# Splitting h for the second matmul: from tile 10 on in PSUM by TensorE and ScalarE, with two output banks

**Trace summary.** One profiled execution on the slowest core, in us unless ns is written; L12 is line 12 of the kernel. 1 busy time (PEld: TensorE's weight loads), 2 busy tenths in 40 slices (PEclk: granted clock), 3 DMA queues, 4 the chain that ended last, 5 costly groups with the idle time before them and its releaser, 6 DMA issues.

```text
span 1279.7 us, 17975 instructions
## 1 busy us (share of the span) xinstructions
PE 1106.0 (86%) x5942; PEld 498.4 (39%) x5942; DVE 948.5 (74%) x2302; ACT 773.1 (60%) x1123; POOL 361.7 (28%) x379
## 2 busy tenths in 40 slices
PE   0787999987778789999999799999799799998776
PEld 0333555544434333332244233332244355554433
DVE  5788898989963797876344888782227889899995
ACT  5368888986312536657715356568246878888631
POOL 2101244444452143100220450002100123344445
PEclk9999999998887989999999899999899899999888
DMA  9200000000010122110000321100000000000000
GB/s 370 75 1 1 2 1 2 1 1 1 1 34 21 45 63 51 46 39 2 1 12 10 79 55 41 37 34 2 1 1 1 1 1 17 18 18 17 18 18 33
DMA packets 22286, 37.44 MB, mean 29 GB/s; under 512 B 5398, under 2 KB 7833, under 8 KB 21532
## 3 DMA queue, kind: packets, MB, share of 16 engines
q1 hardware_dynamic: 21404, 34.54, 8.6%
q0 software_dynamic: 768, 1.57, 0.5%
HBM read 19.17 MB, written 4.21 MB: 18 GB/s over the span
## 4 chain that ended last, share of the span: by engine, by line
PE 59%; DVE 22%; issue 7%; POOL 4%; SPq 3%; ACT 3%; DMA 1%; POOLq 0%; DVEq 0%; ACTq 0%
PE oP L513 12%; PE zP L480 11%; PE xP L623 5%; PE oP L623 5%; PE zP L607 4%; PE zP L551 4%; PE hP L588 3%; PE hP L500 3%; DVE arena L1154 3%; PE hP L648 2%; DVE m L1162 2%; PE zP L648 2%; DVE arena L1102 2%; POOL ln L899 2%; DVE scored L1348 2%
## 5 line engine op out<-in xcount | busy, mean ns | idle before, releaser
L742 ACT ACTIVATE arena<-arena,X 128x2048 int8<-128x2048 f32 x148 | 295.6, 2004 | 4.1 <-DVE X L1134 4.0
L797 ACT ACTIVATE arena<-zP,asc 128x512 f32<-128x512 f32 (+3 forms) x384 | 200.9, 583 | 112.0 <-PE zP L611 79.6
L513 PE MATMUL oP<-T,arena 128*128 128x512 f16 x1024 | 263.0, 404 | 3.2 <-DVE arena L1247 3.1
L480 PE MATMUL zP<-T,arena 128*128 128x512 f16 x1024 | 251.4, 390 | 5.4 <-DVE arena L1094 5.2
L480 PEld LDWEIGHTS zP<-T,arena 128*128 128x128 f16 x1024 | 102.6, 101 | 131.0 <-issue 15.2
L723 ACT ACTIVATE arena<-hP,sc 128x512 f16<-128x512 f32 x128 | 88.3, 690 | 102.5 <-PE hP L500 102.5
L713 ACT ACTIVATE arena<-zP,sc 128x512 f32<-128x512 f32 x128 | 87.8, 688 | 102.0 <-PE zP L485 102.0
L513 PEld LDWEIGHTS oP<-T,arena 128*128 128x128 f16 x1024 | 104.1, 103 | 113.1 <-issue 27.4
L607 PE MATMUL zP<-arena 98*128 98x512 f16 (+3 forms) x384 | 111.7, 337 | 3.1 <-DMA arena<-arena 2.2
L1102 DVE SCALAR_TENSOR_TENSOR arena<-hP,sc,arena 128x512 f16<-128x512 f32 x128 | 95.5, 746 | 13.9 <-ACT arena L723 12.3
L1370 DVE RECIPROCAL arena<-arena 128x128 f32<-128x128 f32 x64 | 57.1, 926 | 61.7 <-ACT arena L810 61.7
(11 more groups left out here) (179 smaller groups left out, 1758.2 us busy)
## 6 DMA issues: line engine op xcount, KB each, us to landing
arena<-arena SPq DMA_DIRECT2D x168, 64.0 KB, 2.0
arena<-in_w_synT SPq DMA_DIRECT2D x4, 1024.0 KB, 8.2
arena<-in_w_outT SPq DMA_DIRECT2D x4, 1024.0 KB, 14.8
out_dram<-x_sb SPq DMA_DIRECT2D x16, 256.0 KB, 2.0
x_sb<-in_x SPq DMA_DIRECT2D x3, 1024.0 KB, 14.0
arena<-in_w_o SPq DMA_DIRECT2D x2, 1024.0 KB, 5.1
arena<-arena POOLq DMA_DIRECT2D x24, 64.0 KB, 1.9
arena<-in_b_syn SPq DMA_DIRECT2D x1, 1024.0 KB, 12.5
```

The source lines that it names most:

```text
L480: pe.matmul(zP[:, c * CW:(c + 1) * CW], part[:, g % 2, k, :], T1[:, k, c * CW:(c + 1) * CW], start=(n == 0 and k == 0), stop=False)
L513: mm = pe.matmul(oP[:, :], part[:, k, :], T2[:, k, :], start=(c == 0 and n == 0 and k == 0), stop=False)
L742: act.activation(junk[:, counted[0] % 2, :], Z[:, g % ZR, :], ACT.Sign, bias=X[:, 2, k:k + 1], accum_out=S[:, k:k + 1]).then_inc(sm["cnt"], 1)
L797: act.activation(PT[:, m // 4 % 2, h, q0:512], colP[m % 3][:, q0:512], ACT.Exp, scale=asc[:, g, 10:11]).then_inc(sm["exp_done"], 1)
```

**Starting point.**

- time, median of 3 (lowest, highest): 1278.7 us (1278.57, 1279.32)
- the profiled execution: its own time, its span: 1281.48 us, 1279.7 us
- PE busy: 1106.0 us (86%)
- DVE busy: 948.5 us (74%)
- ACT busy: 773.1 us (60%)
- POOL busy: 361.7 us (28%)
- mean granted TensorE clock: 0.94
- chain that ended last: PE 59%, DVE 22%, issue 7%, POOL 4%, SPq 3%, ACT 3%

**Reference program.**

```python
def ffn(x):                        # x is (2048, 512), already normalised
    z = x @ ternary_quant(W_syn).T + b_syn         # (2048, 2048)
    k = 204                                        # the top tenth of 2048
    thresh = top_k(z, k)[:, -1:]                   # per token
    hidden = where(z >= thresh, relu(z), 0.0)
    out = hidden @ ternary_quant(W_out).T + b_out  # (2048, 512)
    return layernorm(x + out, gamma, beta)
x = x + 0.5 * ffn(norm(x))
x = x + attention(norm(x))
x = x + 0.5 * ffn(norm(x))
```

**Change tried.** From tile 10 on (lo_here false) the rest of h is made in another way. The transposes of a chunk leave its PSUM bank open (stop=False); once ScalarE has written the high part, TensorE multiplies it by minus the identity into the same bank (h_less_hi), and ScalarE copies what is left to fp16 (h_rest). For that h has to be in its fp16 units already when it is turned, so the scale SH goes into evac's scale (ZSC), for all tiles, and z_units computes it before the first slot; h_hi and h_lo have no scale any more. From tile 10 to 14 ScalarE does the second normalisation as one activation with a bias that GpSimd prepares. mm2 of tiles 11, 13 and 15 writes to the first bank of zP in place of oP. From slot 18 on ScalarE goes through its work in the order of drain_slot, and TensorE does ok_rows after mm2. The diff, without the lists of names:

```diff
@@ -260,7 +261,7 @@
                  "h_set hT_ps hT_hi hT_lo mm2 out_ps y_set stats2 rstd2 yn_set x_new out_done "
-                 "consts2 ch_dve ch_act ch_pool phase "
+                 "consts2 bsyn_in hT_sub hT_lo2 ch_dve ch_act ch_pool phase "
                  "aw_in al_in ab_in a_stats a_rstd a_xn a_turn a_xT p_ps p_out p_max q_max q_scale split_hi split_lo wo_in bo_in "
@@ -369,6 +370,27 @@
+        LO_FROM, Y_FROM = 10, 10
+        def lo_here(i):
+            return i < LO_FROM
+        def lo_done(f, i, c):
+            others = 4 * (f * (NT - LO_FROM) + max(0, i - LO_FROM))
+            if lo_here(i):
+                return sm["hT_lo"], 4 * (f * NT + i) + c + 1 - others
+            return sm["hT_lo2"], others + c + 1
+        def yn_here(i):
+            return not Y_FROM <= i < NT - 1
+        def out_bank(i):
+            return zP[:, 0:D] if i > LO_FROM and i % 2 else oP[:, :]
         def updates(f, s):
@@ -383,7 +405,7 @@
             for v, d in ((b_syn, bsyn), (gamma, gam), (beta, bet)):
-                eng.dma_start(d[:, :], v.partition_broadcast(P)).then_inc(sm["vec_in"], 16)
+                eng.dma_start(d[:, :], v.partition_broadcast(P)).then_inc(sm["bsyn_in" if v is b_syn else "vec_in"], 16)
             w2v = w_outT.rearrange("(k p) o -> p k o", p=P)
@@ -494,27 +516,46 @@
                 if q >= 2:
-                    pe.wait_ge(sm["hT_lo"], q - 1)
+                    pe.wait_ge(*lo_done((q - 2) // (4 * NT), (q - 2) // 4 % NT, q % 4 - 2 if c > 1 else c + 2))
                 for k in range(4):
                     n0 = c * CW + k * P
-                    mm = pe.transpose(hP[:, c % 2, k * P:(k + 1) * P], Z[:, g % ZR, n0:n0 + P], identf[:, :])
+                    o, z = hP[:, c % 2, k * P:(k + 1) * P], Z[:, g % ZR, n0:n0 + P]
+                    if lo_here(i):
+                        mm = pe.transpose(o, z, identf[:, :])
+                    else:
+                        mm = pe.matmul(o, z, identf[:, :], is_transpose=True, start=(k == 0), stop=False,
+                                       skip_group_check=True)
                 mm.then_inc(sm["hT_ps"], 1)
+            def h_less_hi(f, i, c):
+                g = f * NT + i
+                if lo_here(i):
+                    return
+                pe.wait_ge(sm["hT_hi"], 4 * g + c + 1)
+                pe.wait_ge(sm["masks"], 1)
+                pe.matmul(hP[:, c % 2, :], minus[:, :], hThi[:, 4 * c:4 * c + 4, :].rearrange("p k t -> p (k t)"),
+                          start=False, stop=True, skip_group_check=True).then_inc(sm["hT_sub"], 1)
             def mm2(f, i, c):
                 g = f * NT + i
-                pe.wait_ge(sm["hT_lo"], 4 * g + c + 1)
+                pe.wait_ge(*lo_done(f, i, c))
+                o = out_bank(i)
                 if c == 0:
...
                     pe.wait_ge(sm["sum_read"], 3)
-                    if g:
+                    if i > LO_FROM:
+                        pe.wait_ge(sm["z_evac"], 4 * NT * (f + 1))
+                        pe.wait_ge(sm["y_set"], g - 1)
+                    elif g:
                         pe.wait_ge(sm["y_set"], g)
...
                     for k in range(4 * c, 4 * c + 4):
-                        mm = pe.matmul(oP[:, :], part[:, k, :], T2[:, k, :],
+                        mm = pe.matmul(o, part[:, k, :], T2[:, k, :],
                                        start=(c == 0 and n == 0 and k == 0), stop=False)
...
                     pe.wait_ge(sm["orow_in"], 16)
-                    mm = pe.matmul(oP[:, :], bones[:, :], brow[:, N:N + D], start=False, stop=True)
+                    mm = pe.matmul(o, bones[:, :], brow[:, N:N + D], start=False, stop=True)
                 mm.then_inc(sm["mm2"], 1)
@@ -653,7 +694,8 @@
                         do(mm1, f, s, 1, c)
-                        if c == 2:
+                        late_ok = s >= S_OUT + LO_FROM
+                        if c == 2 and not late_ok:
                             do(ok_rows, f, s, S_SEL)
@@ -662,6 +704,9 @@
                             do(mm2, f, s, S_OUT, c - 2)
+                        if c == 2 and late_ok:
+                            do(ok_rows, f, s, S_SEL)
+                        do(h_less_hi, f, s, S_OUT, c)
                     for i in out_tiles(f, s):
@@ -711,17 +756,32 @@
                 act.activation(Z[:, g % ZR, c * CW:(c + 1) * CW], zP[:, c * CW:(c + 1) * CW], ACT.Copy,
-                               scale=SC1).then_inc(sm["z_evac"], 1)
+                               scale=ZSC).then_inc(sm["z_evac"], 1)
...
                     act.wait_ge(sm["mm2"], 4 * (g - 1) + c + 1)
-                else:
-                    act.wait_ge(sm["scales_set"], 2)
-                act.activation(hThi[:, 4 * c:4 * c + 4, :].rearrange("p k t -> p (k t)"), hP[:, c % 2, :], ACT.Copy,
-                               scale=SH).then_inc(sm["hT_hi"], 1)
+                act.activation(hThi[:, 4 * c:4 * c + 4, :].rearrange("p k t -> p (k t)"), hP[:, c % 2, :], ACT.Copy)\
+                    .then_inc(sm["hT_hi"], 1)
+            def h_rest(f, i, c):
+                if lo_here(i):
+                    return
+                done, value = lo_done(f, i, c)
+                act.wait_ge(sm["hT_sub"], value)
+                act.activation(hTlo[:, 4 * c:4 * c + 4, :].rearrange("p k t -> p (k t)"), hP[:, c % 2, :], ACT.Copy)\
+                    .then_inc(done, 1)
+            def normal2(f, i):
+                g = f * NT + i
+                if yn_here(i):
+                    return
+                act.wait_ge(sm["rstd2"], g + 1)
+                act.wait_ge(sm["x_new"], g - 1)
+                act.activation(yt[:, g % 2, :], y[:, g % 2, :], ACT.Identity, scale=ln2[:, g % 2, 3:4],
+                               bias=ln2[:, g % 2, 2:3]).then_inc(sm["yn_set"], 1)
@@ -816,9 +876,29 @@
+            def drain_slot(f, s):
+                do(h_rest, f, s, S_OUT + 1, 3)
+                do(h_hi, f, s, S_OUT, 0)
+                do(normal2, f, s, S_FIN + 1)
+                count(f, s, 4)
+                do(h_rest, f, s, S_OUT, 0)
+                do(h_hi, f, s, S_OUT, 1)
+                count(f, s, 3)
+                do(h_rest, f, s, S_OUT, 1)
+                do(h_hi, f, s, S_OUT, 2)
+                count(f, s, 2)
+                do(h_rest, f, s, S_OUT, 2)
+                do(h_hi, f, s, S_OUT, 3)
+                count(f, s, 1)
+                count(f, s, 0)
             for f in range(NF):
                 for s in slots:
+                    if s >= S_OUT + LO_FROM:
+                        if s == S_OUT + LO_FROM:
+                            do(h_hi, f, s, S_OUT + 1, 3)
+                        drain_slot(f, s)
+                        continue
                     do(evac, f, s, 2, 3)
@@ -873,6 +953,7 @@
             link(pool.tensor_scalar(identm[:, :], identf[:, :], MASK, None, ALU.mult))
+            link(pool.tensor_scalar(minus[:, :], identf[:, :], -1.0, None, ALU.mult))
             link(pool.memset(causal[:, :], 0.0))
@@ -897,8 +978,14 @@
                 link(pool.tensor_scalar(ln2[:, g % 2, 2:3], ln2[:, g % 2, 1:2], EPS, None, ALU.add))
-                pool.tensor_tensor(ln2[:, g % 2, 3:4], ln2[:, g % 2, 2:3], nhalf[:, :], ALU.pow)\
-                    .then_inc(sm["rstd2"], 1)
+                rstd = pool.tensor_tensor(ln2[:, g % 2, 3:4], ln2[:, g % 2, 2:3], nhalf[:, :], ALU.pow)
+                if yn_here(i):
+                    rstd.then_inc(sm["rstd2"], 1)
+                else:
+                    link(rstd)
+                    link(pool.tensor_tensor(ln2[:, g % 2, 2:3], ln2[:, g % 2, 0:1], ln2[:, g % 2, 3:4], ALU.mult))
+                    pool.tensor_scalar(ln2[:, g % 2, 2:3], ln2[:, g % 2, 2:3], -1.0, None, ALU.mult)\
+                        .then_inc(sm["rstd2"], 1)
@@ -1021,12 +1108,9 @@
-            def hidden_scales():
-                scale_of(1, S2)
-                link(dve.tensor_scalar(S2, S2, 1e-15, None, ALU.max))
-                dve.wait_ge(sm["consts_set"], 16)
-                dve.wait_ge(sm["vec_in"], 48)
+            def z_units():
+                dve.wait_ge(sm["bsyn_in"], 16)
                 link(dve.tensor_reduce(sc[:, 17:18], bsyn[:, :], AX.X, ALU.max, apply_absolute_value=True))
@@ -1034,6 +1118,13 @@
                 link(dve.tensor_scalar(SH, sc[:, 20:21], HTOP, None, ALU.mult))
+                dve.tensor_tensor(ZSC, SC1, SH, ALU.mult).then_inc(sm["scales_set"], 1)
+            def hidden_scales():
+                scale_of(1, S2)
+                link(dve.tensor_scalar(S2, S2, 1e-15, None, ALU.max))
+                dve.wait_ge(sm["consts_set"], 16)
+                dve.wait_ge(sm["vec_in"], 32)
                 dve.scalar_tensor_tensor(SC2, S2, 1.0 / HTOP, sc[:, 19:20], ALU.mult, ALU.mult)\
@@ -1052,6 +1143,8 @@
                 dve.wait_ge(sm["scales_set"], 4)
+                link(dve.tensor_tensor(SIG, SIG, SH, ALU.mult))
+                link(dve.tensor_tensor(sc[:, 21:22], sc[:, 21:22], SH, ALU.mult))
```

(20 more changed lines are left out.)

**Outcome.** The edit saved 1.1% of the run time.

The changed kernel takes 1264.4 us (median of 4, 1262.9 to 1264.8), the kernel before 1278.8 us beside it: a ratio of 0.9887 with a 95% interval of 0.9867 to 0.9907. It is faster by 14.4 us, clear of noise, where 24.7 had been forecast, and it lies 0.4 us above the range. That is 1.1%. Its 0.93 for "faster" is borne out as a difference clear of noise; if less than 2% counts as the same, the outcome is "same", to which it gave 0.03, and its own 1254 us (1.9%) would have been "same" too.

What follows compares the result with a forecast made beforehand. From tile 10 on VectorE's loop was taken to bound each slot at 15.02 us; gains of 1 + 4 x 3.0 = 13 us per pass, over two passes, gave 1278.7 - 26, about 1253, with a little lost 1254 us, range 1248 to 1264.

Steps and rivals of the forecast that it cites:

- faster: Outcome for the whole kernel's time, given 0.93, with 1254 us predicted.
- same: Outcome of an unchanged time for the whole kernel, given 0.03.
- The relief of VectorE: Slots from tile 10 on: four splits and one normalisation leave VectorE's loop, 15.02 us becoming about 11.7, 12.0 with waits.
- the first such slot gains 1 us: First slot without first matmuls: ScalarE's counts and copies near 14 us, so it gains only 1 us.
- 12.0 with new small waits: Slots from tile 10 on: VectorE's loop falls from 15.02 us to about 11.7, or 12.0 including new small waits.
- The second slot was put at 12 us: Second slot without first matmuls: three counts on ScalarE, its work about 12 us.
- Two passes have the same loop: Both passes over the tiles: the gain of 13 us per pass comes twice.
- The last tiles: nothing net: End of the pass, set by TensorE: a 0.7 us wait for the residual goes, four subtractions come, no net change.
- The subtractions: TensorE from tile 10 on: four more operations of 512 columns, under 0.24 us each, still fitting at full clock.
- 26 us expected in the slots: Slots without first matmuls in both passes: 1 + 4 x 3.0 = 13 us gained per pass, taken off 1278.7.
- the rival mechanism: Before second matmuls: 2 us counts and half-clock TensorE stretch the TensorE-ScalarE circle to 15.5 us a slot, about 1283; slower 0.04.

**Why the forecast had the direction right and the gain too large.**

A slot here is the stretch between two starts of keep_top, VectorE's zeroing of what lies under the threshold. In the last five of each block, the drain slots, no first matmuls are left. A count is a pass of ScalarE over 128x2048 for the threshold search, and the flag is VectorE's one-column result of that search, which TensorE sums and VectorE reads back before the next keep_top.

**The relief of VectorE is the gain, and its size came out right, in part by luck.** The forecast said that each drain slot is a loop on VectorE of 15.02 us, and that without four splits and one normalisation it takes 12.0. In the first block the slots from the third on take 12.06, 12.04 and 12.33 us. With both jobs given back to VectorE for all tiles they took 14.9 and the kernel 1276.1 us, so 11.7 of the 14.4 us come from this relief and what goes with it. The forecast's 12.0 was 11.7 and 0.3 for small waits that it did not name; the measured slot holds a collision of 0.9 us (below), and with that removed it took 11.40 and 11.41 us. So the loop without it was 0.3 us shorter than forecast and the new waits 0.3 to 0.4 us longer, and the two errors offset each other. The normalisation alone is worth 1.35 us a slot, not its 0.46 us of VectorE's time: VectorE waited 0.81 us for GpSimd's power as well. With it alone put back the good slots took 13.42 us and the kernel 1269.4 us.

**The step that failed: "the first such slot gains 1 us", bound by four counts on ScalarE.** It lost 2.6 and 3.4 us (17.65 and 18.38 us, from 15.02 and 15.03). ScalarE did not set it: VectorE, whose loop makes the slot, shows no wait for a count in the drain slots. Two parts of the change meet there. The flag matmul now stands behind the matmuls of the next tile, which is harmless only when these never wait for VectorE; and the second bank is used from tile 11 on, so tile 10's matmuls wait until VectorE has read tile 9's sum. VectorE waited 3.97 us for the flag (final block). This is the main cause of the missing gain: with tile 10 on the second bank too, the slot took 14.03 and 14.60 us and the kernel 1256.2 us, 8.2 us less of the 10.3 that were missing. These 14 us are the forecast's own number, but by luck: with the bank's wait gone VectorE still shows no wait for a count. The slot was 2.0 us longer than a good one by two splits of tile 9 (0.69 and 0.60 us), the normalisation of tile 8 (0.46) and a 0.22 us gap. These jobs leave VectorE from tile 10 on, so the slot of tile 10's second matmul still has those of the tiles before, and the forecast had taken them off. Moving the flag forward in that slot alone gave only 2.4 us (1262.0), because the last count and with it the next update stood behind the same matmuls: VectorE then waited 1.71 us for that count. And with one bank for all tiles every drain slot became like this one, 16.2 us in the mean, and the kernel 1292.0 us, slower than before. The forecast mentioned the two banks only for the end; in fact without the second bank the change is a loss.

**"12.0 with new small waits" left out a collision that costs 0.9 us a slot, 0.4 more than its forerunner did before.** GpSimd's three operations on the output start when `below` ends. Before, a split stood between `below` and MAX8, and they ended with a 16-element operation of VectorE, which took 0.72 us beside them and takes 0.17 now. The kernel before:

```profile
1218.34 1.26 POOL L910 TENSOR_TENSOR x_sb<-x_sb,arena 128x512 f32<-128x512 f32 x1
1218.91 0.72 DVE L1163 SCALAR_TENSOR_TENSOR e<-e,m 128x16 f32<-128x16 f32 x1
```

With the split gone MAX8 ends earlier, and GpSimd's last addition (1.27 us) covers the flag operation, of one column: 0.92 to 1.16 us in the ten drain slots, where it takes 0.22 in every other slot. Holding the addition back until the flag is set made it 0.22 us again, and the kernel took 1252.8 us, 11.6 less; 3.5 of these lie in the two first drain slots, more than the collision itself, since eight matmuls of TensorE took 1.89 and 3.32 us there in place of 3.25 and 3.57. The Trainium skill, "SBUF — State Buffer", section "Who interferes with whom", states the rule: "A DVE instruction with two SBUF inputs contends with a GpSimd instruction that reads SBUF". The flag operation has two such inputs, and the trace agrees, with 1.14 us against 0.22. Even an operation of one column is held until the other engine's ends: in the final block the addition ends at 1209.73 us and the flag operation at 1209.75.

**The second slot was put at 12 us and took 13.43 and 13.97.** Tile 9's normalisation is still on VectorE there, with its wait of 0.81 us for GpSimd. The forecast had counted ScalarE's load for that slot and missed that this job, done one slot after the splits, leaves VectorE one slot later than they do.

**"Two passes have the same loop" held for the order, not for the last 0.5 us.** In the final block the good slots take 12.6 us, 0.57 more than in the first. All of it lies between two steps of VectorE at the end of the slot, the statistics of the output and their aggregation, between which VectorE reads the flag and does not branch off: 0.77 us against 0.21. The kernel before had 0.21 there in both blocks. Why the same code takes longer at its second place in the program was not settled.

**"The last tiles: nothing net" was too careful.** The ends gave 1.8 and 2.0 us. In the chain that ended last, TensorE has seven blocks of eight second matmuls left after the last keep_top in the kernel before, and six in the one after, since it no longer lags a block behind. The subtractions cost 0.22 us each in that chain, as forecast.

In sum: 26 us expected in the slots, less 8.0 for the first, 3.0 for the second and 2.2 for the other six, plus 3.8 at the ends, is 16.6 us, against 17.0 between the two profiled executions and 14.4 between the medians.

**TensorE at half clock, the rival mechanism, stayed small.** TensorE's second and third visits to each chunk did not stretch the slot: the granted clock was 1.00 in the good slots (0.84 in the same slots before), and TensorE was busy for 10.5 of 12.6 us. Only in the first drain slot, after 3.16 and 3.50 us of idleness, did eight matmuls take 3.25 and 3.57 us, where eight take 1.89 at full clock. They stood ahead of the flag, so there the half clock made up 1.4 and 1.7 us of the loss that the bank began.

**What to carry to other kernels.**

When an engine's queue is reordered so that a small result stands behind larger work, check in the first and the last slot of the new order that nothing in that work waits for the engine that needs the result; here one tile on the wrong bank cost 8 us. When work leaves a loop, everything that was timed by it moves closer together: look for the neighbours it had kept apart, above all VectorE and GpSimd operations that read SBUF at the same time. When the change begins at a certain tile, count in the first slots the jobs of the tiles before that are still left on the old engine (2.0 and 1.4 us here). And an operation moved off the critical engine is worth its duration and the wait ahead of it (0.46 and 0.81 us here).

**What the runs showed that I had not expected.**

- The hold between GpSimd and VectorE goes both ways. GpSimd's addition of one column takes 2.23 us whenever it starts beside keep_top (two SBUF inputs, 2.32 us) and 0.22 us at the end of the span, where nothing runs beside it. That, with the power after it, is VectorE's 0.81 us wait.
- The same idleness of TensorE was followed by either clock. With one bank, eight matmuls took 3.24 and 3.57 us after 2.77 us of idleness and 1.89 us after 2.78; after 3.75 us they took 1.89. What decides it no run here shows, and so a slot with such a gap can't be forecast from these runs to better than 1.7 us.
- The wait between statistics and aggregation, with a register load and an untaken branch in it, is 0.2 us in some slots and 0.5 to 0.8 in others of the same program.
